# Four small reorderings around the head norms and the MLP of a macaron block

## The chip, the cores and the metric

The kernel runs on one core of a Trainium2 chip. The metric is the device time of one execution in microseconds; the time before is the median of three runs.

## The reference

The input is 4 sequences of 512 tokens of 128 features. A feed-forward part (two layers of local attention with an MLP), a causal attention of 16 heads, and the same feed-forward part again are added up. The change touches the layers of the feed-forward part alone:

```python
def _layer(x, wqkv, qs, ksc, wo, lg, lb, w1, b1, w2, b2):
    h = shift_token(x)
    q, k, v = jnp.split(h @ wqkv, 3, axis=-1)      # 8 heads of 64
    q = l2norm(q) * qs                             # t / clip(norm(t), 1e-12)
    k = l2norm(k) * ksc
    q, k = rotary_xpos(q, k)
    o = local_attention(q, k, v)                   # windows of 64, softmax
    x = x + o @ wo
    h = shift_token(x)
    h = (h - mean(h)) / sqrt(var(h) + 1e-5) * lg + lb
    a, g = jnp.split(h @ w1 + b1, 2, axis=-1)
    return x + (a * gelu(g)) @ w2 + b2

x = x + 0.5 * ffn(layernorm(x))                    # two layers
x = x + attention(layernorm(x))
x = x + 0.5 * ffn(layernorm(x))                    # two layers
```

## The kernel before

A feed-forward layer runs through 16 tiles of 128 tokens, four to a sequence, as a pipeline of steps. In one step the tile `t0` gets its q, k and v products and head norms, `t1` (one tile older) the rotation and the transposes, `t2` the scores and the softmax, `t3` the product with the values, and `t4` the output projection; in every fourth step (`mlp_due`, j = 3) the MLP of the whole sequence follows. Each engine has a program of its own in the order of its `step`, and semaphores join them. The head norms go round the engines: ScalarE squares, VectorE sums and guards against zero, ScalarE takes the logarithm and the exponential, and VectorE multiplies. GpSimd has the sine part of the rotation, a part of the rotated sum, the softmax's normalisation and the high part of the next tile's input (the products use split operands).

Of the kernel before, what the change touches and what calls it, by code (L numbers as in the profile page):

```python
# [36 lines left out]
HEADS, DH, WIN = 8, 64, 64  # L37
# [75 lines left out]
def macaron(nc, x, W_attn, b_attn, W_proj, b_proj, wqkv, q_scale, k_scale, wo, ln_g, ln_b,  # L113
# [3 lines left out]
    ALU, ACT, AX = mybir.AluOpType, mybir.ActivationFunctionType, mybir.AxisListType.X  # L117

    ctx = ExitStack()
    with ctx:  # L120
        def sb(name, shape, dt=F):
            return ctx.enter_context(nc.sbuf_tensor(name, shape, dt))
# [15 lines left out]
        cb = sb("cb", [128, 5, 128], BF)  # L138
        identb, mask_start, mask_inner, mask_qk, mask_kq = (cb[:, i, :] for i in range(5))
        cc = sb("cc", [128, 2])  # L140
        xT = sb("xT", [128, BATCH, SEQ])
        yT = sb("yT", [128, BATCH, SEQ + 2])
        zT = sb("zT", [128, BATCH, SEQ + 2])
# [33 lines left out]
        sq = carve(1024)  # L177
        nrm = carve(3, 16)
# [91 lines left out]
        ss_done = sem("ss_done")  # L270
# [850 lines left out]
        def _(act):  # L1121
# [27 lines left out]
            def norms_of_heads(t):  # L1149

                n = num(t)
                act.wait_ge(ssc_done, n + 1)
                A(nrm[:, 2, :], nrm[:, 1, :], ACT.Ln, scale=65536.0).then_inc(lnq_done, 1)
                act.wait_ge(lnq_done, n + 1)
                if not isinstance(t[1], int) or n:
                    act.wait_ge(qn_done, n)
                A(rn, nrm[:, 2, :], ACT.Exp, scale=-0.5).then_inc(r_done, 1)  # L1157
# [13 lines left out]
            def k_evict(t):  # L1171
                n = num(t)
                act.wait_ge(qktr_done, n + 1)
                if late(t, 1):
                    act.wait_ge(sc_done, n)
                A(kT[:, t[2] % 2, :, :], tr_ps[:, 512:1024].rearrange("p (h n) -> p h n", h=4),
                  ACT.Copy).then_inc(kt_done, 1)
# [22 lines left out]
            def o_evict(t):  # L1200
                n = num(t)
                act.wait_ge(pv_done, n + 1)
                if not isinstance(t[1], int) or n:
                    act.wait_ge(wo_done, n)
                A(oT, o_ps.rearrange("p (k n) -> p k n", k=4), ACT.Copy).then_inc(oev_done, 1)
# [36 lines left out]
            def step(L, b, j, live=True):  # L1242
                t0, t1, t2, t3, t4 = stages(L, b, j, live)
                mlp_due = t4 is not None and j == 3
                if t2 is not None:
                    softmax(t2, range(0, 4))
                    softmax(t2, range(4, 8))
                if t3 is not None:
                    pt_evict(t3)
                if mlp_due:  # L1250
                    mlp_squares(t4)
                if t0 is not None:
                    squares(t0)
                if opens(L, b):
                    last_batch(j)
                if mlp_due:
                    q = norm_index(t4[0], t4[1])
                    log_deviation(q, o_ps, 0)
                    inverse_deviation(q, 0)
                if t1 is not None:  # L1260
                    q_upper(t1)
                    k_evict(t1)
                if t3 is not None:
                    o_evict(t3)
                if t0 is not None:
                    norms_of_heads(t0)
                    v_evict(t0)
                if opens(L, b) and j == 2:
                    attention_deviation()
                if mlp_due:  # L1270
                    mlp(t4)
# [207 lines left out]
        def _(dve):  # L1479
# [9 lines left out]
            def sum_squares(t):  # L1489
                n = num(t)  # L1490
                dve.wait_ge(sq_done, n + 1)
                V.reduce_sum(nrm[:, 0, :], sq.rearrange("p (g d) -> p g d", d=DH), AX).then_inc(ss_done, 1)  # L1492
                dve.wait_ge(ss_done, n + 1)
                if not isinstance(t[1], int) or n:
                    dve.wait_ge(lnq_done, n)
                V.tensor_scalar(nrm[:, 1, :], nrm[:, 0, :], 1e-24, None, ALU.max).then_inc(ssc_done, 1)

            def normalise(t):
                n, k = num(t), t[2] % 2
# [9 lines left out]
            def rotate(t):  # L1509
                (L, b, j), n = t, num(t)  # L1510
                k = j % 2
                dve.wait_ge(qn_done, n + 1)
                if isinstance(b, int) and n in (0, 16):
                    dve.wait_ge(tables_done, L + 1)
                if late(t, 1):
                    dve.wait_ge(qr_done, n)
                    dve.wait_ge(kr_done, n)
                V.tensor_tensor(rc.rearrange("p (c h d) -> p c h d", c=2, h=HEADS),  # L1518
                                qn.rearrange("p (c h d) -> p c h d", c=2, h=HEADS),
                                cosT[:, L % 2, j, :, :].rearrange("p c (o d) -> p c o d", o=1)  # L1520
                                .broadcast_to((128, 2, HEADS, DH)), ALU.mult).then_inc(rotc_done, 1)
# [53 lines left out]
            def mlp_copy(t):  # L1575
                nq = 4 * t[0] + t[1]
                q = norm_index(t[0], t[1])
                dve.wait_ge(cen_done, q + 1)
                V.tensor_copy(hc[:, :], o_ps).then_inc(hc_done, 1)
# [73 lines left out]
            def step(L, b, j, live=True):  # L1653
                t0, t1, t2, t3, t4 = stages(L, b, j, live)
                mlp_due = t4 is not None and j == 3
                if t0 is not None and j == 0:
                    low_part(t0)
                first_step = L == 0 and isinstance(b, int) and b == 0 and j == 0
                if first_step:
                    block_norm(1, 1)  # L1660
                    masks()
                    tables(0)
                if t2 is not None:
                    row_max(t2, 0)
                    row_max(t2, 1)
                if mlp_due:
                    residual(t4)
                if t1 is not None:
                    rotate(t1)
                if t3 is not None:  # L1670
                    pt_evict(t3)
                if mlp_due:
                    mlp_copy(t4)
                if t1 is not None:
                    rotated_rest(t1)
                if t4 is not None and not mlp_due:
                    residual(t4)
                if t2 is not None:
                    reciprocal(t2)
                if t0 is not None and not mlp_due:  # L1680
                    sum_squares(t0)
                if t1 is not None:
                    q_lower(t1)
                if mlp_due:
                    mlp_norm(t4)
                    if t0 is not None:
                        sum_squares(t0)
                if t0 is not None and j < 3:
                    low_part((L, b, j + 1))
                if t0 is not None:  # L1690
                    normalise(t0)
                if first_step:
                    block_norm(2, 2)
                    block_norm(3, 3)
                if opens(L, b) and j == 0:
                    slot(*TAIL[1])
                if opens(L, b) and j == 1:
                    slot(*TAIL[3])
                if opens(L, b) and j == 2:
                    dve.wait_ge(hc_copied, 1)  # L1700
                    block_norm(SECOND_NORM + 3, 3)
                if mlp_due:
                    mlp(t4)
# [215 lines left out]

            V.memset(rows[:, :], 0.0).then_inc(rows_zero, 1)  # L1920
            V.memset(cc[:, 0:1], 1e-5)
            for b in range(BATCH):
                V.memset(yT[64:128, b, 0:1], 0.0)
                last = V.memset(zT[64:128, b, 0:1], 0.0)
# [29 lines left out]
        def _(pool):  # L1954
# [59 lines left out]
            def step(L, b, j, live=True):  # L2014
                t0, t1, t2, t3, t4 = stages(L, b, j, live)
                if t0 is not None and j == 0:
                    high_part(t0)
                if opens(L, b) and j == 0:
                    drop_later_keys(PAIRS - 1)
                    high_part((2, 0, 1))  # L2020
                    pool.wait_ge(m_st, 3 * PAIRS)
                    pool.wait_ge(m_pv, 4 * BATCH)
                    zero_layers()
                    return
                if t1 is not None:
                    sine_part(t1)
                    rotated_q(t1)
                if t2 is not None:
                    normalise(t2)
                if t0 is not None and j < 3:  # L2030
                    high_part((L, b, j + 1))

            def set_slot(k):

# [103 lines left out]
```

## Time and profile before

| | |
|---|---|
| median of 3 runs | 1072.79 us (1070.07 to 1081.84) |
| the profiled execution's own time | 1079.36 us |
| its span | 1077.6 us |
| PE busy | 941.7 us (87%) |
| DVE busy | 834.4 us (77%) |
| ACT busy | 677.9 us (63%) |
| POOL busy | 450.5 us (42%) |
| mean granted TensorE clock | 0.957 |

PE is TensorE, DVE VectorE, ACT ScalarE and POOL GpSimd. Busy times overlap, and the busy time of PE is modelled from pipelined matmuls, so a share of 87% doesn't say that TensorE is full. An instruction that is held up after it started counts as busy for all of that time.

### The profile page before, as it was taken

What the parts mean: (1) busy time and instruction counts of PE and PEld (TensorE: products, weight loads), DVE (VectorE), ACT (ScalarE), POOL (GpSimd) and SP (SyncE); (2) the same over time, 40 slices, a digit from 0 to 9 for tenths busy, and PEclk for the clock granted to TensorE, in tenths of its full rate; (3) what the DMA queues carried; (4) which work ended last, traced back from release to release, by engine and by line L of the source; (5) the groups of instructions that cost most, each with busy time, mean ns of one, the idle gap of its engine ahead of it and who ended that gap; (6) DMA issues with size and microseconds to landing.
All of it is one profiled execution on the core that took longest, in us unless ns stands there. A gap on an engine that the chain in (4) does not pass through costs nothing. (4 is left out here: it accounts for less than half of the span.)

```text
span 1077.6 us, 23436 instructions
## 1 busy us (share of the span) xinstructions
PE 941.7 (87%) x8157; PEld 642.8 (60%) x8157; DVE 834.4 (77%) x1377; ACT 677.9 (63%) x1848; POOL 450.5 (42%) x485
## 2 busy tenths in 40 slices
PE   6679999989898997879989986889898999989886
PEld 3556667676766665434445533676766667676654
DVE  4798888797978876486868854887978879797964
ACT  3457676677676675235656564677676676667664
POOL 3456345464534453031424224573534444353520
PEclk8789999999999999678999998999999999999999
DMA  6100010010101002102202000010101100010011
GB/s 207 40 21 22 19 29 19 19 30 14 29 20 28 21 19 67 32 22 69 65 28 89 3 2 11 21 30 12 28 19 28 23 20 21 21 29 19 20 28 32
DMA packets 30203, 34.46 MB, mean 32 GB/s; under 512 B 5511, under 2 KB 21175, under 8 KB 30135
## 3 DMA queue, kind: packets, MB, share of 16 engines
q1 hardware_dynamic: 28663, 33.04, 11.9%
q8 instruction: 39, 0.64, 0.2%
q10 hardware_dynamic: 1152, 0.52, 0.2%
q14 instruction: 29, 0.24, 0.1%
q0 software_dynamic: 320, 0.01, 0.0%
HBM read 6.10 MB, written 1.05 MB: 7 GB/s over the span
## 5 line engine op out<-in xcount | busy, mean ns | idle before, releaser
L1187 ACT ACTIVATE arena<-PS,arena 128x128 f32<-128x128 f32 x512 | 179.9, 377 | 146.4 <-DVE arena L1549 146.4
L1978 POOL TENSOR_TENSOR arena<-arena,sinT 128x512 f32<-128x512 f32 x128 | 172.0, 1365 | 171.5 <-DVE arena L1504 171.5
L1997 POOL TENSOR_TENSOR arena<-arena 128x1024 f32<-128x1024 f32 x64 | 121.8, 1904 | 91.8 <-DVE arena L1557 91.8
L643 PE MATMUL PS<-arena 128*64 128x128 f32 x1024 | 126.6, 278 | 21.5 <-DVE arena L1541 21.3
L643 PEld LDWEIGHTS PS<-arena 128*64 128x64 f32 x1024 | 112.2, 139 | 51.2 <-issue 49.7
L645 PE MATMUL PS<-arena 128*64 128x128 f32 x1024 | 127.8, 279 | 0.0
L1991 POOL TENSOR_TENSOR arena<-arena 128x256 f32<-128x256 f32 x64 | 57.4, 897 | 156.5 <-DVE arena L1518 154.6
L645 PEld LDWEIGHTS PS<-arena 128*64 128x64 f32 x1024 | 112.2, 139 | 0.0
L1187 ACT ACTIVATION_READ_ACCUMULATOR arena<-PS,arena 128x1 f32 x512 | 110.9, 217 | 0.0
L1518 DVE TENSOR_TENSOR arena<-arena,cosT 128x1024 f32<-128x1024 f32 x64 | 101.9, 1593 | 0.6
L599 PE MATMUL PS<-wqkv_s,h_in 128*128 128x512 f32 x192 | 89.8, 468 | 13.3 <-DVE h_in L1486 12.3
L620 PE MATMUL PS<-C,arena 128*128 128x128 f32 x512 | 68.9, 278 | 36.8 <-DVE arena L1529 18.4
L620 PEld LDWEIGHTS PS<-C,arena 128*128 128x128 f32 x512 | 56.9, 143 | 64.9 <-POOL arena L1991 35.6
L1549 DVE TENSOR_REDUCE arena<-PS 128x4 f32<-128x512 f32 x128 | 85.7, 686 | 12.3 <-PE PS L645 9.7
L1504 DVE TENSOR_TENSOR arena<-PS,arena 128x1024 f32<-128x1024 f32 x64 | 78.0, 1219 | 17.3 <-ACT arena L1157 17.1
L1337 ACT ACTIVATE arena<-PS 128x1024 f32<-128x1024 f32 x64 | 65.2, 1022 | 36.4 <-PE PS L964 35.9
L1492 DVE TENSOR_REDUCE arena<-arena 128x16 f32<-128x1024 f32 x64 | 76.3, 1193 | 13.6 <-ACT arena L1139 13.6
L674 PE MATMUL PS<-arena 128*64 128x64 f32 x2048 | 75.4, 228 | 8.6 <-ACT arena L1197 5.7
L1139 ACT ACTIVATE arena<-PS 128x1024 f32<-128x1024 f32 x64 | 66.4, 1037 | 21.9 <-PE PS L601 20.9
L674 PEld LDWEIGHTS PS<-arena 128*64 128x64 f32 x2048 | 66.8, 141 | 20.7 <-issue 13.6
L601 PE MATMUL PS<-wqkv_s,h_in 128*128 128x512 f32 x192 | 78.6, 410 | 0.0
L600 PE MATMUL PS<-wq_low,h_in 128*128 128x512 f32 x192 | 78.6, 409 | 0.0
(200 smaller groups left out, 2102.2 us busy)
## 6 DMA issues: line engine op xcount, KB each, us to landing
arena<-arena SPq DMA_DIRECT2D x128, 128.0 KB, 2.3
arena<-nsq SPq DMA_DIRECT2D x72, 128.0 KB
arena<-in_L_ffn_wqkv_dram SPq DMA_DIRECT2D x2, 768.0 KB, 6.9
arena<-constants_dram SPq DMA_DIRECT2D x1, 768.0 KB, 6.9
arena<-arena SPq DMA_DIRECT2D x48, 4.0 KB, 1.8
out_dram<-arena SPq DMA_DIRECT2D x3, 256.0 KB, 2.3
w_s<-in_L_ffn_w_dram SPq DMA_DIRECT2D x1, 682.0 KB, 8.5
arena<-in_L_attn_x_dram ACTq DMA_DIRECT2D x8, 64.0 KB, 3.4
```

The source lines that it names most:

```text
L599: mm(out, hi, w_hi, start=True, stop=False)
L600: mm(out, hi, w_lo, start=False, stop=False)
L601: return mm(out, lo, w_hi, start=False, stop=True)
L620: last = tr(tr_ps[:, i * 128:(i + 1) * 128], qr[:, i * 128:(i + 1) * 128], ident)
L643: mm(o[0:64].rearrange("p (a c) -> p a c", a=2), qz[:, h, 0:64], split, start=False, stop=h % 4 == 3)
L645: last = mm(o[64:128], qz[:, h, 64:128], keys, start=False, stop=h % 4 == 3)
L674: last = mm(o_ps[r:r + 64, c:c + 64], val[:, h * 64:(h + 1) * 64], pT[:, h, 64 * w:64 * w + 64], start=True, stop=True)
L1187: last = A(p_s[:, k, h, :], sc_ps[:, h * 128:(h + 1) * 128], ACT.Exp, bias=nmax[:, k, h:h + 1], accum_out=den[:, k, h:h + 1])
L1518: V.tensor_tensor(rc.rearrange("p (c h d) -> p c h d", c=2, h=HEADS), qn.rearrange("p (c h d) -> p c h d", c=2, h=HEADS), cosT[:, L % 2, j ...
L1549: V.reduce_max(nmax[:, k, h], PS[:, 3 + half, :].rearrange("p (h n) -> p h n", h=4), AX, negate=True).then_inc(max_done if half else maxlo ...
L1978: last = P.tensor_tensor(rs[:, 512 * c:512 * c + 512].rearrange("p (h a d) -> p h a d", h=HEADS, a=2), swapped, sinT[:, L % 2, j, c, :].re ...
L1997: P.tensor_tensor(p_s[:, k, :, :], p_s[:, k, :, :], rden[:, k, :].rearrange("p (h o) -> p h o", o=1).broadcast_to((128, HEADS, 128)), ALU. ...
```

## The change

It makes four edits. ScalarE takes the logarithm and the exponential of the head norms in front of the eviction of the attention's output in steps without an MLP; in steps with one they stay behind it. VectorE's guard, a `tensor_scalar` with the maximum of 1e-24, becomes a maximum over pairs: the sums are written to every second element of a buffer whose other elements hold 1e-24, and a reduction takes the larger of each pair. In MLP steps VectorE's copy of the centred activations moves in front of the eviction of the transposed probabilities. GpSimd casts the high part of the next tile in front of the softmax's normalisation.

```diff
+        sums = sb("sums", [128, 16, 2])
...
                 if t1 is not None:
                     q_upper(t1)
                     k_evict(t1)
+                if t0 is not None and not mlp_due:
+                    norms_of_heads(t0)
                 if t3 is not None:
                     o_evict(t3)
+                if t0 is not None and mlp_due:
+                    norms_of_heads(t0)
                 if t0 is not None:
-                    norms_of_heads(t0)
                     v_evict(t0)
...
             def sum_squares(t):
                 n = num(t)
                 dve.wait_ge(sq_done, n + 1)
-                V.reduce_sum(nrm[:, 0, :], sq.rearrange("p (g d) -> p g d", d=DH), AX).then_inc(ss_done, 1)
+                V.reduce_sum(sums[:, :, 0:1], sq.rearrange("p (g d) -> p g d", d=DH), AX).then_inc(ss_done, 1)
                 dve.wait_ge(ss_done, n + 1)
                 if not isinstance(t[1], int) or n:
                     dve.wait_ge(lnq_done, n)
-                V.tensor_scalar(nrm[:, 1, :], nrm[:, 0, :], 1e-24, None, ALU.max).then_inc(ssc_done, 1)
+                V.reduce_max(nrm[:, 1, :], sums[:, :, :], AX).then_inc(ssc_done, 1)
...
                 if t1 is not None:
                     rotate(t1)
+                if mlp_due:
+                    mlp_copy(t4)
                 if t3 is not None:
                     pt_evict(t3)
-                if mlp_due:
-                    mlp_copy(t4)
                 if t1 is not None:
                     rotated_rest(t1)
...
             V.memset(cc[:, 0:1], 1e-5)
+            V.memset(sums[:, :, 1:2], 1e-24)
...
                 if t1 is not None:
                     sine_part(t1)
                     rotated_q(t1)
+                if t0 is not None and j < 3:
+                    high_part((L, b, j + 1))
                 if t2 is not None:
                     normalise(t2)
-                if t0 is not None and j < 3:
-                    high_part((L, b, j + 1))
```

## Rows read from the trace of the kernel before

**Rows 1.** The guard's line: duration in ns, shortest, median, longest.

```profile
L1496 DVE TENSOR_SCALAR arena<-arena x64: 174/488/890, 26.5 to 1027.1; 128x16 f32<-128x16 f32 x64
```

**Rows 2.** Timeline of an ordinary step: start us, us, engine, line, operation.

```profile
819.58 1.17 DVE L1492 TENSOR_REDUCE arena<-arena 128x16 f32<-128x1024 f32 x1
...
820.78 0.89 DVE L1496 TENSOR_SCALAR arena<-arena 128x16 f32<-128x16 f32 x1
...
819.74 1.90 POOL L1997 TENSOR_TENSOR arena<-arena 128x1024 f32<-128x1024 f32 x1 [1.63 <-DVE arena L1557]
821.58 0.29 POOL L1964 CAST h_in<-yT 128x128 fp32r x1
...
821.96 0.22 ACT L1157 ACTIVATE arena<-arena 128x16 f32<-128x16 f32 x1
```

**Rows 3.** Timeline of the MLP step behind it: centring matmuls and the copy.

```profile
826.95 1.02 PE L689 MATMUL PS<-zT,C 128*128 x2
...
828.18 0.68 DVE L1579 COPY hc<-PS 128x512 f32<-128x512 f32 x1
```

## The prediction

> Where the change acts, in the two feed-forward blocks, the kernel is bound by a cycle of small hand-overs, above all on VectorE: no engine is full, and the chain of waits returns in every tile to the sum of squares, the guard and the eviction behind it.
>
> The guard is the odd one. Its work on 16 numbers takes 174 ns at best, but 488 ns in the middle and up to 890 ns [rows 1]. In an ordinary step it runs from 820.78 to 821.67, and GpSimd's normalisation ends at 821.64; the reduction just ahead of it ran its 1.17 us beside the same normalisation unharmed [rows 2]. So I read the guard as held until GpSimd lets go, and a reduction over pairs as not held. At about 0.19 us (an estimate from the shortest guard) it gives back some 0.3 to 0.7 us in each of the 48 steps without an MLP; in the 16 with one the guard was not held. What follows on VectorE, the eviction, the low part and the heads' normalisation, needs the exponential on ScalarE, which ran from 821.96 to 822.18 [rows 2]; with the norms ahead of the output's eviction it ends about 0.4 us sooner, and the high part, no longer behind GpSimd's normalisation, is ready in time. So about 0.45 us of each step stays: 48 x 0.45 = 22 us.
>
> In MLP steps the copy started at 828.18, and its matmuls ended at 827.97 [rows 3]: some 0.15 us each, 2 us over 15.
>
> Sum: 1072.8 - 24 = about 1049 us.
>
> The strongest way to slower: the high part's 0.29 us [rows 2] now falls beside VectorE's rotated sum, and if it holds that up in 48 steps while another wait (the keys' eviction, the sine product) takes back the guard's gain, the kernel ends at 1072.8 + 14 = 1087 us.
>
> I predict 1049 us, with 1038 to 1064 us as the range: faster by over 1% 0.87, within 1% 0.10, slower by over 1% 0.03.

## The result and the profile after

The changed kernel took 1061.62 us (median of 4 runs, 1059.47 to 1062.86), the kernel before beside it 1075.3 us (median of 4, 1070.07 to 1081.84). The ratio estimated from the runs is 0.9858, with a 95% interval of 0.9816 to 0.9901: faster by 1.4% (the quotient of the two medians is 0.9873). The profiled execution after took 1059.47 us (span 1057.7 us), that of before 1079.36 us.

| | before | after |
|---|---|---|
| span of the profiled execution | 1077.6 us | 1057.7 us |
| DVE busy | 834.4 us | 811.8 us |
| POOL busy | 450.5 us | 480.8 us |
| ACT busy | 677.9 us | 676.9 us |
| PE busy | 941.7 us | 938.3 us |
| mean granted TensorE clock | 0.957 | 0.958 |

VectorE is busy for 22.6 us less, GpSimd for 30.3 us more. The next fence is the view of single lines after the change: the guard, which answers to [rows 1], and GpSimd's cast of the high part. Columns are shortest, median and longest duration in ns, then first and last start in us.

```profile
L1500 DVE TENSOR_REDUCE arena<-sums x64: 185/186/188, 26.2 to 1007.2; 128x16 f32<-128x32 f32 x64
...
L1969 POOL CAST h_in<-yT x64: 283/1016/1072, 14.3 to 993.0; 128x128 fp32r x48, 128x128 fp32r<-128x128 f32 x16
```

No guard is held any more: all 64 take 0.19 us. The cast took 283/290/295 ns before, and now 1016 ns in the middle.

The timeline of an ordinary step after the change (start us, us, engine, line, operation) answers to [rows 2]:

```profile
795.81 1.11 DVE L1533 TENSOR_TENSOR arena<-arena 128x768 f32<-128x768 f32 x1
...
797.58 1.17 DVE L1496 TENSOR_REDUCE sums<-arena 128x16 f32<-128x1024 f32 x1
798.78 0.19 DVE L1500 TENSOR_REDUCE arena<-sums 128x16 f32<-128x32 f32 x1
799.00 0.68 DVE L1545 COPY arena<-PS 64x512 f32<-64x512 f32 x1
799.60 0.27 DVE L1490 TENSOR_TENSOR h_in<-yT,h_in 128x128 fp32r<-128x128 f32 x1
799.96 1.23 DVE L1508 TENSOR_TENSOR arena<-PS,arena 128x1024 f32<-128x1024 f32 x1
...
796.05 1.02 POOL L1969 CAST h_in<-yT 128x128 fp32r x1
797.74 1.90 POOL L2002 TENSOR_TENSOR arena<-arena 128x1024 f32<-128x1024 f32 x1 [0.67 <-DVE arena L1561]
...
799.47 0.21 ACT L1154 ACTIVATE arena<-arena 128x16 f32<-128x16 f32 x1
799.71 0.21 ACT L1158 ACTIVATE arena<-arena 128x16 f32<-128x16 f32 x1
799.83 0.58 ACT L1206 ACTIVATE arena<-PS 128x512 f32<-128x512 f32 x1
```

The guard ends at 798.97, while GpSimd's normalisation (L2002) runs on to 799.64. The cast (L1969) starts while VectorE adds the rotated parts (L1533, to 796.92) and ends at 797.07. The exponential (L1158) now stands ahead of the output's eviction (L1206). From the start of the sum of squares to the start of the heads' normalisation (L1508) it is 799.96 - 797.58 = 2.38 us; the same stretch before was 822.50 - 819.58 = 2.92 us.

The MLP step behind it, timeline as in [rows 3]:

```profile
813.67 1.02 PE L690 MATMUL PS<-zT,C 128*128 x2
...
814.73 0.69 DVE L1583 COPY hc<-PS 128x512 f32<-128x512 f32 x1 [0.47 <-PE PS L690]
```

The copy now starts 0.04 us after the centring matmuls end, and VectorE waits 0.47 us for them; before, it started 0.21 us after them.

To see where the time left, cut each trace at the start of the heads' normalisation of tiles 0, 31, 32 and 63: first feed-forward part, middle (the last steps of the layer before, the handover and the causal attention, with one guard and few other instructions that the change touches), second feed-forward part. The view of windows gives, per line, start and end, length, busy us of each engine, granted clock, DMA share and GB/s. Before:

```profile
27.16:397.42 370.26, 331.03 (x3090) 244.27 (x3090) 309.63 (x462) 249.95 (x778) 182.13 (x159) 0.97 0.10 24
397.42:663.80 266.38, 229.22 (x1631) 121.00 (x1630) 176.38 (x388) 140.30 (x210) 78.80 (x148) 0.89 0.13 39
663.80:1027.80 364.00, 328.90 (x3085) 241.27 (x3084) 307.49 (x440) 251.12 (x781) 173.99 (x156) 0.99 0.10 23
```

After:

```profile
26.96:387.17 360.21, 329.96 (x3088) 243.59 (x3088) 299.30 (x462) 249.33 (x778) 195.01 (x159) 0.97 0.10 23
387.17:654.25 267.08, 227.62 (x1631) 120.38 (x1630) 176.30 (x388) 140.40 (x210) 78.78 (x148) 0.90 0.13 39
654.25:1007.90 353.65, 328.48 (x3085) 241.53 (x3084) 295.23 (x440) 250.70 (x781) 191.36 (x156) 0.99 0.10 23
```

The two feed-forward parts fell from 734.26 to 713.86 us, by 20.4 us; the middle stayed (266.38 and 267.08 us). By kind of step: an interval runs from the start of one tile's heads' normalisation to that of the next, and j is the number of the tile that it ends at in its sequence of four. The values are means of the nine intervals of sequences 1 to 3 in the first, second and fourth layer.

| interval ending at the tile | before | after | difference |
|---|---|---|---|
| j = 1 | 10.05 us | 9.56 us | -0.49 us |
| j = 2 | 9.96 us | 9.33 us | -0.63 us |
| j = 3 | 12.21 us | 12.10 us | -0.11 us |
| j = 0 (with the MLP) | 15.84 us | 15.68 us | -0.16 us |
| four tiles | 48.06 us | 46.67 us | -1.39 us |

### The profile page after: what moved, and what is told of

The parts are those of the page before. It is cut to its first block and busy times, and to the rows that moved or that the text cites. A ratio compares the mean times of both kernels' runs of the same rounds, so it can differ in the third digit from the quotient of the medians.

```text
span 1057.7 us, 23437 instructions
## 1 busy us (share of the span) xinstructions
PE 938.3 (89%) x8157; PEld 641.7 (61%) x8157; DVE 811.8 (77%) x1378; ACT 676.9 (64%) x1848; POOL 480.8 (45%) x485
## 5 line engine op out<-in xcount | busy, mean ns | idle before, releaser
L2002 POOL TENSOR_TENSOR arena<-arena 128x1024 f32<-128x1024 f32 x64 | 121.8, 1904 | 64.1 <-DVE arena L1561 64.1
L1508 DVE TENSOR_TENSOR arena<-PS,arena 128x1024 f32<-128x1024 f32 x64 | 78.0, 1219 | 17.8 <-ACT arena L1158 16.7
L1496 DVE TENSOR_REDUCE sums<-arena 128x16 f32<-128x1024 f32 x64 | 76.4, 1194 | 13.4 <-ACT arena L1140 13.4
```

What stands on the lines that cost most here:

```text
L2002: P.tensor_tensor(p_s[:, k, :, :], p_s[:, k, :, :], rden[:, k, :].rearrange("p (h o) -> p h o", o=1).broadcast_to((128, HEADS, 128)), ALU. ...
```

## What held the guard

The trace of before answers this by itself. Of the 64 old guards, 45 started while GpSimd's normalisation was running, and each of these ended 0.02 to 0.04 us after that normalisation did (0.26 to 0.89 us long). The other 19 met none and took 0.17 to 0.20 us. The holding also works the other way, as the cast above shows: it now starts while VectorE adds the rotated parts, and ends 0.15 us after that, 1.02 us long.

The Trainium skill, "SBUF — State Buffer", section "SBUF: two separate sides", states that VectorE and GpSimd share one pair of SBUF ports, that of VectorE's instructions those in a two-port mode or with two inputs in SBUF take it, and that whichever instruction takes it first keeps it to its end while the other fully blocks. The trace agrees, by these 0.02 to 0.04 us. The Trainium skill, "VectorE: DVE Perf Modes", section "The perf-mode tier table", lists only the simplest mode for a reduction and a double rate from two ports for a `tensor_scalar` on fp32 in SBUF. That fits the two forms of the guard: a 16-number `tensor_scalar` held, and a reduction of the same numbers never.

## The experiments

All are compared with the kernel before on the same chip. "Feed-forward parts" are the first and third windows together, cut as above, in the profiled execution.

### The guard alone

```diff
-                V.reduce_sum(nrm[:, 0, :], ...)
+                V.reduce_sum(sums[:, :, 0:1], ...)
...
-                V.tensor_scalar(nrm[:, 1, :], nrm[:, 0, :], 1e-24, None, ALU.max)
+                V.reduce_max(nrm[:, 1, :], sums[:, :, :], AX)
```

> Only the guard over pairs; the three orders stay as before. First theory (the old guard was held by GpSimd's normalisation, and the release is the main cause): every guard takes 0.19 us, and the step times fall into j = 1 and j = 2. But the heads' normalisation is then held by ScalarE's exponential behind the output's eviction (it ended at 822.18 where the normalisation started at 822.50 before) and by the late high part, so only about 0.25 us stays in these 32 steps and 0.14 us in 16 more: 8 + 2 = 10 us, a ratio of 0.990 to 0.992. Rival (the orders carry the gain, the guard's hold would have been waited out anyway): a ratio of 0.997 to 1.000 with guards of 0.19 us.

Measured: 0.9959 of before (0.9923 to 0.9996). That lies outside the 0.990 to 0.992 of the first theory, and the interval reaches into the rival's 0.997 to 1.000. Every guard took 0.19 us. The feed-forward parts fell by 6.8 us, to 727.50 us, and the intervals are 9.89 us into j = 1, 9.71 into j = 2, 12.13 into j = 3 and 15.85 into j = 0. An ordinary step of it, timeline:

```profile
821.03 0.19 DVE L1497 TENSOR_REDUCE arena<-sums 128x16 f32<-128x32 f32 x1
821.25 0.68 DVE L1542 COPY arena<-PS 64x512 f32<-64x512 f32 x1
822.27 0.29 DVE L1487 TENSOR_TENSOR h_in<-yT,h_in 128x128 fp32r<-128x128 f32 x1 [0.34 <-POOL h_in L1966]
823.03 1.23 DVE L1505 TENSOR_TENSOR arena<-PS,arena 128x1024 f32<-128x1024 f32 x1 [0.47 <-ACT arena L1158]
...
822.05 0.59 ACT L1206 ACTIVATE arena<-PS 128x512 f32<-128x512 f32 x1
822.53 0.22 ACT L1154 ACTIVATE arena<-arena 128x16 f32<-128x16 f32 x1
822.78 0.22 ACT L1158 ACTIVATE arena<-arena 128x16 f32<-128x16 f32 x1
```

What the guard gave back turned into two waits: 0.34 us for the late high part (L1966) and 0.47 us for the exponential, which stands behind the output's eviction. These waits are those of the first theory, but the guard alone kept less than the 10 us that I expected.

Even this gain goes with something else. GpSimd makes the sine part of the rotation in two instructions, and VectorE the cosine part in one. In an interval into j = 2, first before, then with the guard alone:

```profile
815.01 2.28 DVE L1518 TENSOR_TENSOR arena<-arena,cosT 128x1024 f32<-128x1024 f32 x1
...
813.70 2.50 POOL L1978 TENSOR_TENSOR arena<-arena,sinT 128x512 f32<-128x512 f32 x2 [1.92 <-DVE arena L1504]
...
815.65 1.33 DVE L1519 TENSOR_TENSOR arena<-arena,cosT 128x1024 f32<-128x1024 f32 x1
...
814.62 3.51 POOL L1980 TENSOR_TENSOR arena<-arena,sinT 128x512 f32<-128x512 f32 x2 [2.37 <-DVE arena L1505]
```

In the first the cosine product waits for the second sine product; in the second it goes in between the two. Before, six of the nine intervals into j = 2 had the first order and took 10.08 to 10.09 us, and three had the second and took 9.71 to 9.72 us. With the guard alone all nine had the second order and took 9.70 to 9.72 us. So in these steps the released guard is worth nothing beyond the order; whether its release brings the order about is not shown.

### The orders alone

The changed kernel with the old `tensor_scalar` guard; its three orders stay.

> The three orders (logarithm ahead of the output's eviction, high part ahead of GpSimd's normalisation, MLP copy ahead of an eviction) with the old guard. First theory: the guard stays held until GpSimd's normalisation ends (0.8 to 0.9 us in steps j = 1 and 2), so the eviction behind it starts as late as before; only the MLP copy's 0.15 us x 15 = 2 us stays: a ratio of 0.996 to 1.000. Rival (the orders carry the gain): 0.986 to 0.991.

Measured: 0.9998 (0.9962 to 1.0034), feed-forward parts 733.49 us against 734.26 us. The guard is held as before (174/530/891 ns). All nine intervals into j = 2 have the order in which the cosine product waits (10.08 to 10.10 us). The orders give nothing without the guard, and the rival falls.

### GpSimd's normalisation on two heads of eight, with the old guard

```diff
-                P.tensor_tensor(p_s[:, k, :, :], p_s[:, k, :, :], rden[:, k, :] ... (128, HEADS, 128)
+                P.tensor_tensor(p_s[:, k, 0:2, :], p_s[:, k, 0:2, :], rden[:, k, 0:2] ... (128, 2, 128)
```

The other six heads are left without the division.

> The kernel before with its old guard and old orders, but GpSimd normalises only the first two of eight heads; the other six stay without the division, so its normalisation is shorter. First theory (the guard is held by GpSimd's normalisation): that takes about 0.5 us and is over when the sum of squares ends, so every guard takes about 0.17 us, and none 0.3 to 0.9; the high part is early too; the ratio is 0.986 to 0.992. Rival (the guard waits for something else, as its own operand or ScalarE's logarithm): guards of 0.26, 0.49 and 0.89 us remain, and the ratio is 0.998 to 1.002.

Measured: 0.9926 (0.9893 to 0.9959), a little above the expected range. The line of the old guard, durations in ns, and the timeline around one of its long ones:

```profile
L1496 DVE TENSOR_SCALAR arena<-arena x64: 174/175/845, 27.4 to 1016.3; 128x16 f32<-128x16 f32 x64
...
220.00 0.70 DVE L1496 TENSOR_SCALAR arena<-arena 128x16 f32<-128x16 f32 x1
...
219.72 0.94 POOL L2057 MEMSET arena<- 32x1024 f32 x1 [0.32 <-POOL h_in L1964]
```

With the normalisation down to 0.61 us, 61 of 64 guards ran free at 0.18 us or less; three, of 0.70 to 0.84 us, did not, and each of these ended 0.03 to 0.04 us after a GpSimd memset of 0.94 us. The guard was not touched, so what held it before is GpSimd's normalisation, and another GpSimd instruction in the same place does so too. The heads' normalisation still waited 43.2 us in 53 places for the exponential, and the intervals are those of the guard alone (9.89 and 9.71 us), with the cosine product in between the sine products in all nine into j = 2.

### The logarithm back behind the output's eviction

The changed kernel with one part undone:

```diff
-                if t0 is not None and not mlp_due:
-                    norms_of_heads(t0)
                 if t3 is not None:
                     o_evict(t3)
-                if t0 is not None and mlp_due:
+                if t0 is not None:
                     norms_of_heads(t0)
```

> The changed kernel with one part undone: ScalarE takes the logarithm and the exponential behind the output's eviction again; the guard over pairs, the early high part and the MLP copy stay. Theory (the guard's release is worth little by itself, because ScalarE's exponential comes next, and only the earlier logarithm lets it through): the heads' normalisation waits for the exponential in nearly every step, the intervals into j = 1 and j = 2 are about 9.9 and 9.7 us as with the guard alone, and the ratio is 0.991 to 0.996. Rival (the high part was what held the guard's gain back): intervals of 9.55 and 9.35 us as in the changed kernel, and a ratio of 0.984 to 0.988.

Measured: 0.9892 (0.9856 to 0.9929), feed-forward parts 720.53 us, 6.7 us more than in the changed kernel. The intervals into j = 1 and j = 2 are 9.88 and 9.70 us, as the theory has it. What the heads' normalisation waited for, from the view of its line:

```profile
  ACT arena L1158: 43.2, 52
```

In the changed kernel this wait is 16.7 us in 30 places. The two ratios, 0.9892 and 0.9858, have intervals that overlap, so the worth of the logarithm is read from the traces and not from the times. The ratio came out a little under the expected range; the interval into j = 3 is 11.62 us here, shorter than the 12.13 us of the guard alone. What the early logarithm saves into j = 2 it does not keep: the intervals into j = 2 and j = 3 add up to 21.33 us here and to 21.43 us in the changed kernel. Its gain is in those into j = 1 (9.56 against 9.88 us) and j = 0 (15.68 against 15.91 us).

### The high part back behind GpSimd's normalisation

The changed kernel with `normalise(t2)` ahead of `high_part((L, b, j + 1))` again.

> The changed kernel with one part undone: GpSimd casts the high part behind its normalisation again; the guard over pairs, the early logarithm and the MLP copy stay. Theory (the logarithm is the partner of the guard): VectorE's low part waits some 0.3 us for the high part, but the heads' normalisation behind it comes only 0 to 0.35 us later, so the intervals are 9.55 to 9.65 us into j = 1 and 9.35 to 9.6 us into j = 2, and the ratio is 0.985 to 0.991. Rival (the high part is as much needed as the logarithm): intervals of about 9.9 and 9.7 us, and a ratio of 0.992 to 0.997.

Measured: 0.9862 (0.9818 to 0.9906), feed-forward parts 715.51 us, 1.65 us more than in the changed kernel. From the view of the low part's line, its wait for the high part:

```profile
  POOL h_in L1969: 9.3, 29
```

The interval into j = 1 grew by 0.26 to 9.82 us, above what I expected, but the next one shrank by 0.12 to 9.21 us, below it, so nearly half of it is given back. The high part is a minor partner.

### The cosine product always first

```diff
                 for c in (1, 0):
+                    if c == 0:
+                        pool.wait_ge(rotc_done, n + 1)
                     src = qn[:, 512 * c:512 * c + 512]
```

> The kernel before, but GpSimd's second sine product waits for VectorE's cosine product, so that the cosine product always goes first where the two meet. Theory of the order (which of the two comes first is a race in the kernel before, and the slow outcome costs 0.38 us into j = 2 and 0.15 us into j = 1): the cosine product never takes over 1.4 us in these steps, the interval into j = 2 is about 9.7 us in all of them and not 10.09, and the kernel takes 0.993 to 0.997 of before, near the 1070 us of its fastest run; the guard stays held for 0.89 us. Rival (the order costs nothing, 9.71 against 10.09 has another cause): intervals as mixed as before, a ratio of 0.999 to 1.003.

Measured: 1.0152 (1.0093 to 1.021), slower, and a miss for both. The cosine product did go first, but the wait that enforced this cost more than the order: the interval into j = 0 rose to 16.72 us, and that into j = 2 was 9.93 us. The tile of the MLP step has its cosine product behind the whole MLP on VectorE, and the second sine product, which was done before that, now waits for it: 7.94 us in the step around 951 us. Whether the order of the two in the kernel before sets the spread of its runs stays open.

## Why the prediction was right in direction and somewhat too large

**What held the guard: right.** The prediction read the old guard, a `tensor_scalar` on 16 numbers, as held by GpSimd's softmax normalisation, and a reduction as not held. In the trace before, 45 of 64 guards started during that normalisation and ended 0.02 to 0.04 us after it; the other 19 took 0.17 to 0.20 us, among them 15 of the 16 in steps with an MLP. With the normalisation cut to two of eight heads, and the old guard left in place, 61 of 64 guards fell to 0.18 us or less, and the other three ended 0.03 to 0.04 us after a GpSimd memset. With the guard over pairs, all take 0.19 us, and VectorE's busy time fell by 22.6 us (834.4 to 811.8 us).

**The main cause of the measured outcome** is the release of the guard, which pays only together with the moves behind it. The three orders with the old guard took 0.9998 of before (0.9962 to 1.0034), and the guard alone 0.9959 (0.9923 to 0.9996). All four together took 0.9858 (0.9816 to 0.9901). In the profiled executions the two feed-forward parts took 734.26 us before, 727.50 us with the guard alone and 713.86 us with all four. The traces show why: with the guard alone the heads' normalisation waited 0.47 us, in an ordinary step, for ScalarE's exponential behind the output's eviction. In the kernel with everything but the early logarithm that wait adds up to 43.2 us, against 17.1 us before and 16.7 us with it, and the feed-forward parts take 720.53 us. So the early logarithm holds 6.7 of the 20.4 us; this rests on the traces, as the interval of that kernel's time, 0.9892 of before (0.9856 to 0.9929), overlaps that of the changed kernel's. The other 13.7 us come with the guard, the early high part and the early copy. No run puts the copy back alone, so its own share is not shown.

In what follows, an interval runs from the start of one tile's heads' normalisation to that of the next. It is named by the tile that it ends at: j = 0 to 3 in each sequence, where the one into j = 0 contains the MLP. The figures are means of nine.

**That the earlier logarithm would let the gain through: right, but not in every step.** The prediction had the exponential end about 0.4 us sooner. Counted from the start of the sum of squares it ended 0.65 us sooner into j = 1, 0.17 us into j = 2 and 0.43 us into j = 0. In one ordinary step before and after, it ended 2.60 and 2.34 us after that start, and the heads' normalisation started 2.92 and 2.38 us after it. What the logarithm gains into j = 2 is lost again into j = 3: the two intervals add up to 21.43 us with it and to 21.33 us without.

**The high part: needed less than thought.** The prediction counted it among what makes the gain stay. With it put back alone the kernel took 0.9862 of before, and the feed-forward parts 1.65 us more: the low part waited 0.34 us for it, and nearly half of what that cost came back in the next step (9.82 us into j = 1, but 9.21 us into j = 2, against 9.56 and 9.33 us). The feared opposite, that this cast would hold up VectorE's rotated sum, did not come: the cast itself was held (290 to 1016 ns), and the sum was not (median 1024 and 1018 ns). That held-up cast explains most of GpSimd's 30.3 us of added busy time, which fell into idle time: GpSimd stood idle in front of its normalisation for 91.8 us in all before, and for 64.1 us after.

**The MLP copy: about as predicted in these runs, but its worth depends on the rest.** The prediction had it at 0.15 us. It now starts 0.04 us after the matmuls that it copies, and not 0.21 us, and the interval into j = 3 fell by 0.11 us: from 12.26 us in six cases and 12.12 us in three to 12.10 us. In the kernel without the early logarithm it seems worth about 0.5 us: that interval was 12.13 us with the guard alone, and 11.62 us with the guard, the early high part and the early copy. That it is the copy and not the high part is inferred from the kernel with the short normalisation, where the high part is early too and the interval is 12.12 us. So the worth of the copy and that of the early logarithm do not add up.

**The term that was mis-sized is the sum of 24 us**, 22 us of it from "about 0.45 us of each" of 48 ordinary steps. Measured by the intervals it was 0.49 us into j = 1, 0.63 us into j = 2, but only 0.16 us into j = 0. There the guard took only 0.33 us in the mean of 16 before, against 0.80 and 0.84 us in the next two, so at 0.19 us it gave back 0.14 us and not the 0.3 to 0.7 us that the prediction gave every ordinary step. The mean of the three, 0.43 us, is near the guess, and the feed-forward parts fell by 20.4 us in the two profiled executions. But the medians differ by 13.7 us, and the ratio of 0.9858 makes it 15 us. The step that failed is taking a gain read off one profiled execution from the median of other runs: the profiled execution before, at 1079.36 us, lay 4.1 us above the median of its four runs, and the one after, at 1059.47 us, 2.1 us below that of its four. In that profiled execution of before, six of nine intervals into j = 2 were 10.08 to 10.09 us and three 9.71 to 9.72 us. In the long ones VectorE's cosine product waited for the second of GpSimd's two sine products and was 2.28 us long, in the short ones it went in between the two (1.32 us). Against the short ones the change gives 0.38 us, not 0.63 us, and the guard alone gives nothing (9.71 us in all nine). The order does not explain the gain of all four edits: where the cosine product waited in both kernels, the intervals into j = 1 fell from 10.10 to 10.12 us to 9.55 to 9.59 us. That the faster runs of before had more of the short ones is argued, not shown; forcing the cosine product first with an added wait took 1.0152 of before and did not settle it. The middle of the kernel also varied from 260.04 to 270.81 us between eight profiled executions, at granted clocks of 0.93 and 0.89 in that stretch, though only one guard and the last steps of the layer before lie in it of what the change touches, so a span taken from one trace can be off by some us either way.

## What to carry to other kernels

Where a tiny VectorE instruction on SBUF has a median far above its minimum, compare its end with the ends on GpSimd: if they coincide, the work isn't slow but waiting, and another form of the same operation (here a reduction over pairs) can remove the wait. Before counting that as gain, look at which operand comes next: 0.7 us of released guard kept only part of its worth until ScalarE's logarithm, GpSimd's cast and VectorE's copy were moved as well, and these moves had no worth without the guard. Take a gain that is read from one trace off that trace's own time, or look at several executions, when the kernel's runs spread by more than a part of the gain.

## What the runs showed of the hardware that was not expected

The holding is mutual, and the instruction already running wins: GpSimd's cast of 128x128 went from 290 to 1016 ns behind VectorE's rotated sum, VectorE's cosine product from 1.2 to 2.3 us behind GpSimd's sine product, and where the cosine product went in between, GpSimd's two sine products took 3.5 to 3.6 us together instead of 2.50 us. Which of them goes first hangs on a few hundredths of a microsecond. In the traces of all kernels but the one that forces the order, the 110 cosine products that started 0.09 to 0.29 us before the end of the first sine product went in between, and the 63 that started 0.03 to 0.04 us after it waited for the second. In the kernel before, intervals into j = 2 with the one order and with the other differed by 0.38 us. A held instruction counts as busy, so GpSimd's busy time rose by 30.3 us in a kernel that became faster.
